# Projection and attention of an AdaLN block in one program block, the first group's maxima between the projection's products

**Trace summary.** The page is one execution under the profiler, slowest core; times in us unless marked ns, Lnnn a source line. Parts: engine busy times, 40 slices in busy tenths (PEclk is TensorE's granted clock), DMA queues, the critical chain, the costliest instruction groups (busy, mean ns, idle before and its releaser), DMA issues. The chain is left out here.

```text
span 1199.1 us, 21598 instructions
## 1 busy us (share of the span) xinstructions
PE 1027.7 (86%) x6026; PEld 600.7 (50%) x6027; DVE 803.7 (67%) x2467; ACT 539.9 (45%) x866; POOL 466.4 (39%) x583
## 2 busy tenths in 40 slices
PE   4999389999999999999955778622999999999995
PEld 2565023333333333333313556511888888888884
DVE  3664398888888888888512988877455555555553
ACT  1666016677667666666740222263333333333331
POOL 0344512222222222222212577770455555555553
PEclk8999559999999999999986676655999999999998
DMA  4453945544454444440026567530344444444443
GB/s 155 144 192 139 126 53 76 71 75 68 68 76 65 70 64 64 64 64 11 14 60 214 186 228 260 199 131 14 72 78 82 81 80 82 81 82 79 79 81 51
DMA packets 84187, 116.18 MB, mean 97 GB/s; under 512 B 13225, under 2 KB 60462, under 8 KB 82962
## 3 DMA queue, kind: packets, MB, share of 16 engines
q1 hardware_dynamic: 67410, 88.23, 32.5%
q0 software_dynamic: 16704, 27.08, 12.3%
HBM read 74.40 MB, written 40.60 MB: 96 GB/s over the span
## 5 line engine op out<-in xcount | busy, mean ns | idle before, releaser
L670 ACT ACTIVATE att_prob<-att_ps 128x384 f32<-128x384 f32 (+2 forms) x384 | 297.7, 813 | 181.1 <-PE att_ps L628 179.4
L580 PE MATMUL att_ps<-att_ks,att_qs 96*128 96x512 bf16 (+3 forms) x768 | 252.2, 346 | 34.7 <-DMA att_ks<-k_parts 19.5
L746 DVE CUSTOM_DVE_ANT_0 att_masked<-att_ps,mask 128x128 bf16<-128x128 f32 (+3 forms) x512 | 234.8, 484 | 23.3 <-PE att_ps L580 21.6
L709 POOL TENSOR_SCALAR_AFFINE_SELECT att_prob<-att_prob 128x256 f32<-128x256 f32 x256 | 103.9, 406 | 363.9 <-ACT att_prob L670 362.4
L628 PE MATMUL att_ps<-att_qs,att_ks 98*128 98x512 bf16 (+3 forms) x768 | 237.4, 330 | 1.7 <-ACT att_prob L670 1.3
L749 DVE TENSOR_REDUCE att_negmax<-att_ps 128x1 f32<-128x512 f32 x256 | 176.2, 688 | 48.1 <-PE att_ps L580 45.5
L580 PEld LDWEIGHTS att_ps<-att_ks,att_qs 96*128 96x128 bf16 x768 | 74.1, 98 | 238.8 <-issue 98.8
L604 PE MATMUL att_ps<-att_prob,att_vs 128*32 128x512 f32 (+3 forms) x1536 | 163.4, 498 | 1.9 <-POOL att_prob L709 1.7
L1378 POOL DMA_INDIRECT exp_gb<-batch_gates,exp_batch x71 | 69.6, 980 | 172.7 <-DVE exp_y L1395 99.2
L1369 POOL DMA_INDIRECT out<-exp_y,exp_token x71 | 112.9, 1590 | 27.5 <-issue 21.0
L1289 PE MATMUL exp_ps<-wuh,exp_xth 128*128 x284 | 119.4, 420 | 1.1 <-DVE exp_xtl L1400 1.1
(11 more groups left out here) (167 smaller groups left out, 1532.5 us busy)
## 6 DMA issues: line engine op xcount, KB each, us to landing
att_qs<-q_parts SPq DMA_DIRECT2D x96, 128.0 KB, 4.5
att_ks<-k_parts SPq DMA_DIRECT2D x96, 128.0 KB, 7.7
exp_x<-x_by_expert SPq DMA_DIRECT2D x71, 129.0 KB, 2.0
wu<-in_wu SPq DMA_DIRECT2D x8, 1024.0 KB, 7.5
q_parts<-prj_parts SPq DMA_DIRECT2D x16, 384.0 KB, 2.5
k_parts<-prj_parts SPq DMA_DIRECT2D x16, 384.0 KB, 2.6
prj_x<-in_x SPq DMA_DIRECT2D x8, 512.0 KB, 4.0
o_heads<-att_out_sb SPq DMA_DIRECT2D x128, 32.0 KB
```

The lines of the kernel that those rows point to most:

```text
L580: nc.tensor.matmul(ps[:, MX + v, 0:n], qs[g][0:PRODUCTS * DH, head, qt * P:(qt + 1) * P], ks[g][0:PRODUCTS * DH, head, k0:k0 + n], start=T ...
L670: nc.scalar.activation(prob[s % 2][:, head, 0:n], ps[:, ST + 2 * (c % 2):ST + 2 * (c % 2) + 2, :].rearrange("p a n -> p (a n)")[:, 0:n], A ...
L709: nc.gpsimd.affine_select(out=both, in_=both, pattern=[[0, 2], [1, P]], compare_op=ALU.is_ge, fill=0.0, base=0, channel_multiplier=-1).the ...
L746: nc.vector.tensor_tensor_reduce(masked[v][:, 0:n], ps[:, MX + v, 0:n], keep["mask"][:, BLK - n:], -1.0, -MASKED, ALU.add, ALU.min, out).t ...
```

**Old kernel.**

| | before |
|---|---|
| time, median of 3 | 1201.69 us (1200.57 to 1201.72) |
| profiled execution, its own time | 1201.36 us |
| its span | 1199.1 us |
| mean granted TensorE clock | 0.901 |
| PE busy | 1027.7 us (86%) |
| DVE busy | 803.7 us (67%) |
| ACT busy | 539.9 us (45%) |
| POOL busy | 466.4 us (39%) |

**Task.**

```python
h = _layernorm(x, axis=-1) * (1 + ca) + sa
q = (h @ wq.T).reshape(B, S, H, Dh).transpose(0, 2, 1, 3)      # k and v the same
scores = jnp.einsum('bhqd,bhkd->bhqk', q, k) / jnp.sqrt(jnp.float32(Dh))
causal = jnp.tril(jnp.ones((S, S), dtype=bool))
scores = jnp.where(causal, scores, -jnp.inf)
attn = jax.nn.softmax(scores, axis=-1)
out = jnp.einsum('bhqk,bhkd->bhqd', attn, v)
...
x = x + ga * out @ wo.T       # then: h = norm(x)..., x = x + gb * experts(h)
```

**Modification.** One program block, `front`, takes the place of `project` and `attend`, without the barrier between them. The stacks of groups 0 and 1 are loaded in steps 3 to 6 of the projection. The first `LEAD` = 62 maxima units and the first turn run in steps 5 to 8, two entries behind each of the 8 products of a step, in PSUM banks 6 and 7. For that the V products use two banks instead of four. The order of the later units in the ring of three banks comes from a table (`PLACE`). The gate rows are computed at the end of step 1 instead of behind the last step, the memsets on GpSimd run ahead of the steps, and the loop over the middle steps is written out.

```diff
+LEAD = HPG * NM + 14
+FIRST_TURN = HPG * NM + 4
+SLOTS, FIRST_STEP = 2 * NB, 5
...
+def slot_entries(j, k):
+    n = SLOTS * (j - FIRST_STEP) + k
+    order = list(FIRST_PLACE)
+    return order[2 * n:2 * n + 2] if n >= 0 else []
...
 @@ sync
+                if j == 2:
+                    sp.wait_ge(s["rows_ready"], 1)
+                    sp.dma_start(dram["mod"], rows[:]).then_inc(s["rows_stored"], 16)
...
                 if back:
+                    if 3 <= j < 3 + 4:
+                        sp.wait_ge(qk_stored[(j - 3) % 2 * 2], 16 * 2)
+                        load_stack((j - 3) // 2, 0, (j - 3) % 2)
...
-            blocks(sp, step)
...
+            steps(step)
+            store_maxima(0, 0)
+            for g in range(2, NG):
+                load_stacks(g, 0)
 @@ tensor
+            def first(entry):
+                e = FIRST_PLACE[entry]
+                v = e % len(FIRST_BANKS)
...
+                if e >= len(FIRST_BANKS):
+                    pe.wait_ge(p_used[v], e // len(FIRST_BANKS))
+                ins = maxima_rows(0, FIRST_BANKS[v]) if entry == "turn" else scores(entry, FIRST_BANKS[v])
+                ins.then_inc(p_done[v], 1)
...
                         ins.then_inc(s["qk_done"], 1)
+                        for entry in slot_entries(j, n):
+                            first(entry)
...
-                        if not early:
-                            pe.wait_ge(s["v_ready"], 4 * (j - 2) + n + 1)
+                        if not early or n >= 2:
+                            pe.wait_ge(s["v_ready"], 4 * (j - 1) + n - 1)
...
-                            ins = nc.tensor.matmul(ps[:, V + n, 0:D], ...
+                            ins = nc.tensor.matmul(ps[:, V + n % 2, 0:D], ...
...
+                        for entry in slot_entries(j, NB + n):
+                            first(entry)
...
+            steps(step)
+            pe.wait_ge(ones_ready, NG)
...
+            for i in range(GROUPS):
+                for c in range(STEPS):
+                    attend(i, c)
+                    if i and c in (1, HPG - 1):
+                        weigh(i - 1, (i - 1) % G, NU - 1, c // 2)
 @@ scalar, behind the steps
+            act.wait_ge(s["xhat_ready"], 2 * B)
+            act.wait_ge(s["low_ready"], 4 * 2 * B)
+            for n in range(4):
+                act.wait_ge(qk_stored[n], 16 * 2 * B)
 @@ gpsimd
+            for g in range(NG):
+                nc.gpsimd.memset(vs[g][:, :, :, DH:], 1.0).then_inc(vs_ready, 1)
...
+            for g in range(NG):
+                nc.gpsimd.memset(ks[g][PRODUCTS * DH:ROWS], 1.0).then_inc(ones_ready, 1)
+            pl.wait_ge(ones_ready, NG)
+            steps(step)
 @@ vector
                 if back:
-                    remainder(0)
-                    remainder(1)
+                    for n in range(2):
+                        remainder(n)
+                        first_at(j, n)
                 if more:
                     normalise(j + 1, 1 - u, not back)
                 if back:
-                    remainder(2)
-                    remainder(3)
+                    for n in range(2, 4):
+                        remainder(n)
+                        first_at(j, n)
+                    for n in range(NB):
+                        first_at(j, NB + n)
+                if j == 1:
+                    gate_rows()
```

More of the change, by code:

```diff
@@ L76, with first_places, ring_places @@
 MAXUNITS = [(qt, k0, min(BLK, (qt + 1) * P - k0)) for qt in range(KT) for k0 in range(0, (qt + 1) * P, BLK)]
+NU, NM = len(UNITS), len(MAXUNITS)
+STEPS = NU * HPG
+GROUPS = G * B
+UNITS_IN_ALL = GROUPS * HPG * NM
+LEAD = HPG * NM + 14
+JOIN = (HPG * NM - LEAD) % (2 * STEPS) // 2
+TURN = JOIN + 1
+FIRST_TURN = HPG * NM + 4
+SLOTS, FIRST_STEP = 2 * NB, 5
+DIAG = [s for s, unit in enumerate(UNITS) if diagonal(unit)]
+FIN = {qb: max(s for s, unit in enumerate(UNITS) if unit[0] == qb) for qb in range(2)}
+LOADS, OUTS = 2 * PRODUCTS, HPG + 1
+assert SLOTS * (2 * B + 1 - FIRST_STEP) * 2 > LEAD
+assert HPG * NM == 2 * STEPS and NU % 2 == 0 and LEAD % 2 == 0 and FIRST_TURN < LEAD
+def first_places():
+    order = list(range(LEAD))
+    order.insert(FIRST_TURN, "turn")
+    return {entry: e for e, entry in enumerate(order)}
+def ring_places():
+    order = []
+    for i in range(GROUPS):
+        for c in range(STEPS):
+            first = LEAD + 2 * (STEPS * i + c)
+            order += [first, first + 1] if first < UNITS_IN_ALL else []
+            order += [("turn", i + 1)] if c == TURN and i + 1 < GROUPS else []
+    return {entry: e for e, entry in enumerate(order)}
+FIRST_PLACE, PLACE = first_places(), ring_places()
 class Ticks:
@@ new lines, in steps, with front @@
+def steps(step):
+    for j in range(2 * B + 1):
+        b, u = divmod(j, 2)
+        step(b, u, j < 2 * B, j > 0, j < 2, b >= B - 1)
+def front(nc, keep, dram):
+    with ExitStack() as ctx:
+        pool = Pool(nc, ctx, "att")
+        NG = G
+        qs = [pool.sb(f"qs{u}", [P, HPG, S], BF16) for u in range(NG)]
+        ks = [pool.sb(f"ks{u}", [P, HPG, S], BF16) for u in range(NG)]
+        vs = [pool.sb(f"vs{u}", [P, KT, HPG, 2 * DH], F32) for u in range(NG)]
+        negmax = [pool.sb(f"negmax{w}", [P, HPG, KT], F32) for w in range(2)]
+        negmax_far = [pool.sb(f"negmax_far{w}", [P, HPG, KT - NB], F32) for w in range(2)]
+        max_high = [pool.sb(f"max_high{w}", [HPG * KT, P], BF16) for w in range(2)]
+        max_mid = [pool.sb(f"max_mid{w}", [HPG * KT, P], BF16) for w in range(2)]
+        masked = [pool.sb(f"masked{v}", [P, BLK], BF16) for v in range(3)]
+        with ExitStack() as soon:
+            early = Pool(nc, soon, "prj")
+            x = [early.sb(f"x{u}", [P, NB, D], F32) for u in range(2)]
+            xhat = [early.sb(f"xhat{u}", [P, NB, D], F32) for u in range(2)]
+            ht = [early.sb(f"ht{u}", [P, KC, BLK], F32) for u in range(2)]
+            PARTS = [("q", 0), ("q", 1), ("k", 0), ("k", 1)]
+            parts = [early.sb(f"parts{n}", [P, 3, BLK], BF16) for n in range(4)]
+            high, mid, low = ([parts[n][:, part] for n in range(4)] for part in range(3))
+            rest = [early.sb(f"rest{n}", [P, BLK], F32) for n in range(4)]
+            shift = early.sb("shift", [P, 2, KC], F32)
+            stats, mv = early.sb("stats", [P, NB, 6], F32), early.sb("mv", [P, NB, 2], F32)
+            var, std, rstd = (early.sb(name, [P, NB], F32) for name in ("var", "std", "rstd"))
+            rows = early.sb("rows", [B, 4, D], F32)
+            sign, size = early.sb("sign", [B, 2, D], F32), early.sb("size", [B, 2, D], F32)
+        prob = [pool.sb(f"prob{w}", [P, HPG, 2 * BANK], F32) for w in range(2)]
+        out_sb = [pool.sb(f"out_sb{w}", [P, BLK], F32) for w in range(2)]
@@ L246, in _, with load_stack, load_stacks, store_maxima @@
         def _(sp):
+            def load_stack(g, b, which):
+                heads = slice(g * HPG, (g + 1) * HPG)
+                stack, name, order = ((qs, "q", (0, 1, 2, 0, 1, 0)), (ks, "k", (0, 0, 0, 1, 1, 2)))[which]
+                for at, part in enumerate(order):
+                    sp.dma_start(stack[g][at * DH:(at + 1) * DH], dram[name][bass.ds(b, 1), part, heads].rearrange(
+                        "a h d s -> (a d) h s")).then_inc(loaded[g], 16)
+            def load_stacks(g, b):
+                for which in range(2):
+                    load_stack(g, b, which)
+            def store_maxima(g, i):
+                if i == 0:
+                    e = FIRST_PLACE["turn"]
+                    sp.wait_ge(p_used[e % len(FIRST_BANKS)], e // len(FIRST_BANKS) + 1)
+                else:
+                    e = PLACE["turn", i]
+                    sp.wait_ge(s_used[e % MXB], e // MXB + 1)
+                for row, part in enumerate((max_high, max_mid)):
+                    r = PRODUCTS * DH + row
+                    sp.dma_start(qs[g][r:r + 1].rearrange("a h (k q) -> a (h k) q", k=KT), part[g % 2][:]).then_inc(m_loaded[g], 16)
+            def store_out(g, b, qb):
+                sp.wait_ge(o_used, FREE + 2 * (G * b + g) + qb + 1)
+                for head in range(HPG):
+                    sp.dma_start(dram["o"][bass.ds(b, 1), g * HPG + head, :, qb * BLK:(qb + 1) * BLK].rearrange("a d s -> (a d) s"),
+                                 out_sb[qb][2 * DH * head:2 * DH * head + DH, :]).then_inc(o_stored[qb], 16)
+                sp.dma_start(dram["sums"][bass.ds(b, 1), g * HPG:(g + 1) * HPG, qb * BLK:(qb + 1) * BLK].rearrange("a h s -> (a h) s"),
+                             out_sb[qb][DH::2 * DH, :]).then_inc(o_stored[qb], 16)
             def load(b, u):
@@ L264, in _, with body @@
                 load(0, u)
-            blocks(sp, step)
-            sp.wait_ge(s["rows_ready"], 1)
-            sp.dma_start(dram["mod"], rows[:]).then_inc(s["rows_stored"], 16)
-            sp.dma_start(dram["gate"][0:B, :], rows[:, GB - GA, :]).then_inc(s["rows_stored"], 16)
+            steps(step)
+            for qb in range(2):
+                sp.sem_inc(o_stored[qb], FREE)
```

(198 more changed lines are left out.)

333 lines of the change are left out of this document (32 added, 301 removed).

**Estimate beforehand.** The prediction saw a serial stretch, not throughput, between projection and attention: 49.8 - 23 (steps 5 to 8) - 3 (gate rows) - 3 (V banks) - 1 (hand-over) + 3 (clock) = 22.8 us gained; predicted 1178.5 us, range 1168 to 1188.

**Outcome.** The kernel now needs 1.1% less time.

| | before | after |
|---|---|---|
| time, median | 1201.6 us (4 runs) | 1188.23 us (4 runs, 1186.56 to 1189.06) |
| ratio | | 0.9891, 95% interval 0.9875 to 0.9907 |
| profiled execution, its own time | 1201.36 us | 1189.06 us |
| its span | 1199.1 us | 1187.3 us |
| mean granted TensorE clock | 0.901 | 0.919 |

The account below looks back on a forecast made before the run.

Parts of the forecast that it names:

- serial stretch: Between projection and attention: key loads, then first maxima with TensorE at half clock; removing it from the path gives 49.8 us.
- hand-over: From projection to attention: last stores and maxima rows expose about 1 us.
- Memsets on GpSimd end before its first work in the projection: Head of the projection: GpSimd's memsets finish before its first work there; no cost was put in the sum.
- Steps 5 to 8 longer by some 23 us: Last four projection steps: about 42 us become 65, from VectorE's maxima work and the chain through two banks.
- Steps 1 to 4 longer by 6 us: Projection: gate rows delay step 2's variance, 3 us; V in two banks waits for ScalarE copies, 3 us.
- A gain of 3 us from full clock at the start of attention: Start of attention: its first 6 us run at full clock, giving back 3 us.
- Attention's steady part unchanged: Attention after its start: the change neither adds nor removes time there.
- The way to slower: From step 5: two-bank gaps halve TensorE's clock, eating 40 us and more, ending near 1208 us; slower given 0.04.

**Why the prediction missed, point by point.**

The main cause of the gain is the serial stretch that went. Between the projection's end (119.90 us) and the first attention product (169.72 us) the kernel before spent 49.8 us on loading key stacks and on the first maxima of attention with TensorE at half clock. Of that, 37.9 us were paid back in a longer projection and the hand-over (from its last product to the first of attention). So attention starts 11.95 us earlier, and the kernel is 13.4 us faster. The forecast was 22.8 us. (The projection runs in steps 0 to 8. A unit of maxima is a TensorE product of scores and VectorE's reduction of it; the change puts 62 of them into steps 5 to 8. The turn transposes the maxima of a group in a bank of their ring. The gate rows are a short VectorE computation on four rows.) The main cause of the shortfall is that four memsets of GpSimd, put at the head of the projection, hold up VectorE and cost 8.9 us. The terms, forecast against measured in the profiles:

| term, us | forecast | measured |
|---|---|---|
| serial stretch removed | 49.8 | 49.8 |
| ahead of step 1 | 0 | -8.9 |
| steps 1 to 4 | -6 | -7.8 |
| steps 5 to 8 and hand-over | -24 | -21.2 |
| first group of attention, clock | +3 | +1.7 |
| other groups of attention | 0 | -2.2 |
| sum at attention's end | 22.8 | 11.4 |

- **The step that failed: "Memsets on GpSimd end before its first work in the projection", so that they cost nothing.** True for GpSimd, but VectorE paid. The four memsets of 2 x 4096 bfloat16 elements, 3.5 us each, ran from 16.4 to 30.4 us, just where VectorE normalises the first block. Each tensor_scalar from SBUF to SBUF that came while one ran ended only with a memset: 3.14 instead of 0.17 us for the variance, 7.36 instead of 1.38 us for the four normalising ones, of which the first two waited. The first transposes, which all later steps follow, started 8.9 us late. With the memsets moved behind steps 5 to 8 alone, both have their old lengths, attention starts 9.2 us earlier, and the kernel takes 1181.1 us instead of 1188.2. This is shown. It is most of the difference between 22.8 and 11.4 us; the other errors add up to 2.5 us only because the shorter steps 5 to 8 cancel half of them. In the kernel before the same memsets started at 127.98 us, in the gap, where VectorE had no work until the first maxima. The Trainium skill, page "SBUF — State Buffer", section "Who interferes with whom", states that VectorE shares one pair of SBUF ports with GpSimd, taken as an exclusive lock by a `tensor_scalar` in a two-port mode, and not by an instruction with at most one SBUF input outside these modes; the trace agrees: the statistics of the same block, between the same memsets, took 1.41 us, as before. In which mode an instruction ran no trace here shows.
- **The trace of the kernel before had a sign of it.** Two tensor_scalar instructions of the gate rows, of the same shape, took 1.37 and 0.41 us there, the first beside work of GpSimd, the second behind it:

```profile
117.23 2.32 POOL L374 TENSOR_TENSOR prj_parts<-prj_rest,prj_parts 128x512 bf16<-128x512 f32 x2 [0.56 <-ACT prj_parts L333]
118.46 1.37 DVE L447 TENSOR_SCALAR prj_sign<-prj_rows 4x512 f32<-4x512 f32 x1
120.46 0.41 DVE L449 TENSOR_SCALAR prj_size<-prj_size 4x512 f32<-4x512 f32 x1
```

With the gate rows moved behind step 8, where GpSimd was idle, the first took 0.41 us too and all gate rows 2.4 us. The forecast read the 1.37 us, and the 4.4 us of all gate rows, as their own cost.
- **Steps 5 to 8 longer by some 23 us (65 instead of 42), because VectorE's maxima and the two banks set their length.** The length was right, 64.65 us, but by luck in its parts, and 42 should have been 44.6: the forecast took a step as 10.36 us, and from transpose to transpose it was 11.2. So they are 20.1 us longer, 21.2 with the hand-over. VectorE's own part was put at 56 us and was 46.7: the forecast summed row lengths, 9.7 us for 16 units, where before the change 59 units and a turn had kept VectorE busy 28.8 us (138.95 to 169.72 us), so 7.8 for 16, as successive rows overlap. And TensorE's own added work was left out. It was busy 58.6 us from the start of step 5 to the first attention product, where it had been 44.1: 14.5 us more for 62 bfloat16 products and one transpose. VectorE was busy 47.2 of these 65.7 us. With its reductions cut to 128 columns, 16.2 us of its work went and only 6.3 us of time, and TensorE was still busy 56.1 us. So of the extension of 21.2 us at least 6.3 us are waits for VectorE, 12.0 us are busy time of TensorE that stays, and 2.8 us are left, 1.2 of them a wait for the DMA of the rows of maxima. What more than two banks would give back was not run.
- **Steps 1 to 4 longer by 6 us, from the gate rows (3) and V in two banks (3).** They were 7.8 us longer: TensorE stood 4.8 us for ScalarE's copies of V and 1.8 us in step 2, where the gate rows hold up VectorE's remainder (q or k less its high part), which frees the bank for the next product. The two edits undone together brought the steps back to 47.2 us, where they were 47.9. Both causes are shown, but they don't add up singly: with four banks alone, step 2 became 3.9 us longer, since TensorE arrived earlier at the same held-up remainder, stood 3.5 us, and was granted half its clock for some 6 us.
- **A gain of 3 us from full clock at the start of attention.** It was 1.7 us: ScalarE's first copy of attention's output comes 13.4 us behind the first attention product, where it was 15.1. The clock was indeed at 2.4 GHz from there on. What else differs at the start, as the two further units done ahead, was not separated.
- **Attention's steady part unchanged.** It is 0.2 us slower in each group (28.49 against 28.28 us), 2.2 us from the first output copy to the last. Reading the turn's bank earlier changed nothing, and 60 units ahead of attention instead of 62 made a group 28.84 us long. The two together, which is the old arrangement, were not run. The cause is open.
- **The way to slower, gaps that halve the clock from step 5 on, did not come about.** The granted clock is 1.00 in all four steps; the longest single wait of TensorE there is 1.9 us. The time given for it, 1208 us, does not follow from its 40 us either, which added to 1178.7 us make 1218.7.

**What to carry to other kernels.**

When an instruction moves from a gap into a busy stretch, ask which other engine works in that stretch and not only whether its own engine is free: 14 us of GpSimd memsets cost nothing that shows in the gap and 8.9 us at the head of the path. A row that is longer than another of the same shape is a question to ask of the trace before its length is used as a price. When work is put between the products of a stage where TensorE is at 100%, its own TensorE time is the first term of the sum; the engine that consumes the results comes second. And before undoing one of two small delays, look for the other just behind it.

**What the runs showed of the hardware.**

- A GpSimd memset over only two partitions (2 x 4096 bfloat16, 3.5 us) holds a VectorE tensor_scalar of 128 x 4 elements from SBUF to SBUF for 3.1 us instead of 0.17. Between two memsets one such instruction gets in: the first normalising one ended 3.1 us behind its start, the second with the next memset. A reciprocal of 128 x 4 elements beside the same memsets took 0.18 us, as before.
- The same memsets put in steps 5 to 8, where no tensor_scalar from SBUF to SBUF ran beside them, cost nothing that shows: steps 5 and 6 last 16.61 and 17.55 us with them, as without.
- TensorE's clock fell to 1.2 GHz behind a stand of 3.5 us in the projection and stayed there for some 6 us of full work, while stands of up to 1.9 us in steps 5 to 8 left it at 2.4 GHz. With the stand gone, the same step ran at 2.4 GHz throughout. The Trainium skill, page "TensorE: Matmul & The Clock Gate", section "What's actually happening", states that the throttled clock is the default and that activity releases it; the trace agrees, in this stretch.
